# A gated cross-attention and expert layer on one core: a reordered front, and a last stretch in two banks

## The chip, the cores and the metric

The kernel runs on one NeuronCore of a Trainium2 chip. A core has five engines that run their own instruction lists and meet only at semaphores: TensorE (PE, matrix products into the eight PSUM banks), VectorE (DVE), ScalarE (ACT), GpSimd (POOL) and SyncE (SP, which issues DMAs). The metric is the device time of one execution in microseconds; a change is judged by the median of repeated runs of both kernels on the same chip.

## The reference

Two batches of 512 tokens, width 128. A cross-attention with a gate, then a layer of eight experts of which each token uses two, again with a gate, both on a layer norm of the running sum:

```
x = x + tanh(g_xattn) * attention(layernorm(x), ctx)          # 77 keys, one head, softmax
s = layernorm(x) @ gate_w.T                                   # 8 scores a token
p = softmax of the two best scores, 0 for the other six experts
h = silu(layernorm(x) @ w1[e]) * (layernorm(x) @ w2[e])       # hidden 256, every expert e
y = sum over e of p[e] * (h @ w3[e])
x = x + tanh(g_ffn) * y
```

All of it is in 32-bit numbers, so no bit of the products may be lost: an operand is split into a high part, which the matrix engine takes at full rate, and the low part that is left, and a product is three matrix instructions (high by high, low by high, high by low).

## The kernel before

The order is written out by hand: each engine has one list, and the semaphores in it say what it waits for. Nothing is scheduled by a planner.

**Front.** Scores of a batch are four tiles of 128 tokens by 77 keys, in PSUM. For each tile DVE scales the scores by the layer norm (`sim_tile`) and finds the maximum (`top_tiles`), ACT takes the exponential and its sum (`exps`), PE transposes it, ACT copies it back (`exp_columns`), PE multiplies with the values (`attend`), and DVE adds the result, times `e_scale`, to x (`residual_tile`). Then comes the second layer norm: statistics (`part_stats`), `variances`, the power -1/2 on POOL (`power`), the normalised rows (`normalise_half`, tile `x_n` in the profile), transposed by PE and split by ACT (`x2_high`) and DVE (`x2_low`). Batch 0 does this by halves of two tiles. From the gate scores DVE finds the best two (`best_two`, ending in `diff`), their places (`places`, ending in `hot`) and the probabilities (`probabilities`: two `p`, then `pr`, `prob_pair`, `prob`, `prob_pair`).

**Steps.** A step s is one half expert (128 hidden columns) of one batch; there are 32. PE makes `H1` and `H2` (`up`, six matrix instructions of 512 columns, in three pairs of banks), ACT makes `silu`, DVE makes `glu` = silu by H2 (`glu_step`), and some steps later `hid` = glu by probability (`hidden_step`; `hid_done(s)` says how many are made by step s). ACT rounds that to `hid_hi`, POOL subtracts to `hid_lo` (`low_part`), and eight steps after its `up` PE adds the step's product into the bank `Y` of its batch (`down`, three matrix instructions). Heads of the weights are split just in time: ACT `w_high(h)` and POOL `w_low(h)`, in batch 0 beside the steps. POOL does them in the order of its list, `w_low(2)` to `w_low(10)`, then the power for batch 1, then `w_low(11)` and `low_part(0)`.

**End.** After step 31 PE has eight `down` left. The low part of step 30 (`LOW_BY_VECTOR`) is DVE's, the others POOL's. Step 31 is added by halves of tokens; each half is then copied by ACT, transposed by PE, added to x by DVE and written out.

Of the kernel before, what the change touches and what calls it, by code (L numbers as in the profile page):

```python
# [11 lines left out]
P = 128  # L12
B = 2
# [24 lines left out]
LAST = (STEPS - 1) % RING  # L38
LOW_BY_VECTOR = STEPS - 2
# [25 lines left out]
def build(nc, x, params_a, params_q, params_b, weights, out, scratch):  # L65
# [3 lines left out]
    with ExitStack() as ctx:  # L69
# [17 lines left out]
        zeros_r = sb("zeros_r", [P, TOK], F32R)  # L87
# [50 lines left out]
        y_col = x_col  # L138
        y_out = x2_n
# [15 lines left out]
        ps_sim = [[PB[1], Y[0]], [Y[1], Y[1]]]  # L155
        ps_e = [[PB[0], H1[0]], [Y[1], Y[1]]]
        ps_o = [[H1[1], H2[0]], [Y[1], Y[1]]]
        ps_x2 = [[PB[1], PB[0]], [Y[1], Y[1]]]
        ps_gate, ps_prob = [Y[0], Y[1]], [Y[0], Y[1]]
        ps_fin = [Y[0], H1[0], H2[0]]  # L160

        def tile_of(banks, b, i, n=D):
            return tiles(banks[b][i // 2], n)[:, i]
# [33 lines left out]
        def _(sp):  # L197
            sp.dma_start(x_in[:, 0], x_rows[0]).then_inc(s_x[0], 16)
            sp.dma_start(par_q[:], params_q).then_inc(s_par_q, 16)
            sp.dma_start(x_in[:, 1], x_rows[1]).then_inc(s_x[1], 16)  # L200
            for q, n in enumerate(PIECES):
                if q == 1:
                    sp.wait_ge(s_par_b, 16)
                h = sum(PIECES[:q])
                sp.dma_start(w_raw[:, h:h + n], weights[:, h:h + n]).then_inc(s_w[q], 16)
# [8 lines left out]
            for half, rows in enumerate(HALF_TILES):  # L214
                sp.wait_ge(s_fin, 2 + half)
# [4 lines left out]
        def _(pool):  # L220
# [60 lines left out]
        def _(act):  # L281
            act.dma_start(par_a[:], params_a).then_inc(s_par_a, 16)
            act.dma_start(par_b[:], params_b).then_inc(s_par_b, 16)
# [17 lines left out]
            def exp_columns(b, k, cols):  # L301
                act.wait_ge(s_et, k + 1)
                act.activation(e_col[:, b, cols], ps_e[b][k % 2][0:J, cols], ACT.Copy).then_inc(s_ec, 1)

            def x2_high(b, k, cols):
                act.wait_ge(s_x2t, k + 1)
                act.activation(x2_hi[:, b, cols], ps_x2[b][k % 2][:, cols], ACT.Copy).then_inc(s_xhi, 1)  # L307
# [25 lines left out]
            x_columns(1)  # L333
            act.wait_ge(s_par_b, 16)
            act.activation(gates[:], par_b[:, C_GX:C_GX + 2], ACT.Tanh).then_inc(s_gates, 1)
            w_high(0)
            exps(0, 0, 1)
            exps(0, 1, 2)
            exps(0, 2, 3)
            exp_columns(0, 0, HALF_COLS[0])  # L340
            exps(0, 3, 4)
            w_high(1)
            exp_columns(0, 1, HALF_COLS[1])
            exps(1, 0, T + 1)
# [21 lines left out]
            for s in range(STEPS):  # L366
# [31 lines left out]
            for half, cols in enumerate(HALF_COLS):  # L398
                if half == 0:
                    act.wait_ge(s_y, STEPS + 1)  # L400
                act.activation(y_col[:, 1, cols], Y[1][:, cols], ACT.Copy).then_inc(s_yc, 1)

        @block.vector
        def _(dve):
# [46 lines left out]
            def residual_half(half):  # L451
                first = 2 * half
                dve.wait_ge(s_o, half + 1)
                all_noted()
                residual_tile(0, first)
                residual_tile(0, first + 1)

            def half_variances(half):
                first = 2 * half
                dve.wait_ge(s_chain, links[0] - 1)  # L460
                part_stats(B, first, x2[:, 0, first])
                dve.wait_ge(s_chain, links[0] - 1)
                part_stats(B, first + 1, x2[:, 0, first + 1])
                variances(B, HALF_TILES[half])

            def normalise_half(half):
                dve.wait_ge(s_rstd, 3 + half)
# [5 lines left out]
            def x2_low(b, k, cols):  # L473
                dve.wait_ge(s_xhi, k + 1)
                dve.tensor_tensor(x2_lo[:, b, cols], ps_x2[b][k % 2][:, cols], x2_hi[:, b, cols].bitcast(F32),
# [54 lines left out]
            dve.wait_ge(s_x[0], 16)  # L530
            for i in range(T):
                part_stats(0, i, x_in[:, 0, i])
# [3 lines left out]
                                     op0=ALU.mult, op1=ALU.add).then_inc(s_wq, 1)  # L536
            dve.wait_ge(s_const, 4)
# [4 lines left out]
            variances(1, all_tiles)  # L542
# [17 lines left out]
            dve.wait_ge(s_rstd, 2)  # L560
            dve.wait_ge(s_sim, 3)
# [3 lines left out]
            dve.wait_ge(s_gates, 1)  # L565
# [6 lines left out]
            all_noted()  # L572
            half_variances(1)
# [307 lines left out]
```

## Time and profile before

| | |
|---|---|
| median of 3 runs | 99.17 us (99.07 to 99.33) |
| the profiled execution | 99.61 us, of which its span is 97.8 us |
| busy share of the span | PE 91%, DVE 67%, POOL 65%, ACT 62% |
| chain of waits | PE 72%, DVE 13%, POOL 6%, nothing that the profile shows 4% |
| granted TensorE clock | 1.00 of full speed in every slice |

The page's chain of waits is followed back from the last instruction: at each instruction to the one that released it, or to the one before it on its engine. An engine that stands in it at a time is the one that a change at that time has to speed up. In the timelines a row is one instruction, or several alike in a row (x2); the bracket at its end says how long the engine was idle before it and who ended that. Instructions of one engine can overlap by some hundredths of a microsecond, so the step from one start to the next is a little shorter than the duration.

### The profile page before, as it was taken

What the parts mean: (1) busy time and instruction counts of PE and PEld (TensorE: products, weight loads), DVE (VectorE), ACT (ScalarE), POOL (GpSimd) and SP (SyncE); (2) the same over time, 40 slices, a digit from 0 to 9 for tenths busy, and PEclk for the clock granted to TensorE, in tenths of its full rate; (3) what the DMA queues carried; (4) which work ended last, traced back from release to release, by engine and by line L of the source; (5) the groups of instructions that cost most, each with busy time, mean ns of one, the idle gap of its engine ahead of it and who ended that gap; (6) DMA issues with size and microseconds to landing.
All of it is one profiled execution on the core that took longest, in us unless ns stands there. A gap on an engine that the chain in (4) does not pass through costs nothing.

```text
span 97.8 us, 1450 instructions
## 1 busy us (share of the span) xinstructions
PE 89.1 (91%) x421; PEld 71.0 (73%) x421; DVE 65.9 (67%) x184; ACT 60.6 (62%) x131; POOL 64.0 (65%) x68
## 2 busy tenths in 40 slices
PE   4999797995999899999999999999999999999760
PEld 3788465975887568888888788888888888885540
DVE  3485889299999955584798565967754966578020
ACT  3238891977684999381656375577994865787020
POOL 6656443968542999997555555579697557469800
PEclk9999999999999999999999999999999999999999
DMA  2989950000000000000000004990000020000003
GB/s 43 341 243 373 420 219 8 0 7 0 0 0 0 3 0 0 0 0 0 0 7 0 0 10 142 348 369 2 0 0 7 0 107 0 0 0 3 0 0 107
DMA packets 2472, 6.75 MB, mean 69 GB/s; under 512 B 280, under 2 KB 920, under 8 KB 2464
## 3 DMA queue, kind: packets, MB, share of 16 engines
q1 hardware_dynamic: 2176, 6.37, 18.1%
q10 hardware_dynamic: 288, 0.28, 0.9%
q8 instruction: 3, 0.05, 0.2%
q14 instruction: 5, 0.04, 0.1%
HBM read 6.11 MB, written 0.54 MB: 68 GB/s over the span
## 4 chain that ended last, share of the span: by engine, by line
PE 72%; DVE 13%; POOL 6%; issue 4%; ACT 2%; DVEq 0%
PE H1a L683 10%; PE H2a L683 9%; PE H1b L683 8%; PE H2b L683 8%; PE Ya L713 4%; PE Yb L713 4%; PE Ya L717 4%; PE Ya L715 4%; DVE glu L517 4%; PE Yb L717 4%; PE Yb L715 4%; POOL hid_lo L249 3%; PE Ya L640 3%; POOL rstd L238 2%; DVE x L448 2%
## 5 line engine op out<-in xcount | busy, mean ns | idle before, releaser
L249 POOL TENSOR_TENSOR hid_lo<-hid,hid_hi 128x512 fp32r<-128x512 f32 x31 | 40.2, 1310 | 15.7 <-ACT hid_hi L364 15.6
L364 ACT ACTIVATE hid_hi<-hid 128x512 fp32r<-128x512 f32 x32 | 19.6, 623 | 1.1 <-DVE hid L527 1.1
L243 POOL TENSOR_TENSOR w_lo<-w_raw,w_hi 128x384 fp32r<-128x384 f32 x16 | 16.0, 1012 | 5.3 <-ACT w_hi L290 4.5
L517 DVE TENSOR_TENSOR glu<-silu,H2a 128x512 f32<-128x512 f32 x16 | 11.0, 686 | 10.8 <-ACT silu L358 10.6
L358 ACT ACTIVATE silu<-H1a 128x512 f32<-128x512 f32 x16 | 9.5, 595 | 10.9 <-PE H1a L683 10.8
L517 DVE TENSOR_TENSOR glu<-silu,H2b 128x512 f32<-128x512 f32 x15 | 10.3, 685 | 6.5 <-ACT silu L358 6.5
L358 ACT ACTIVATE silu<-H1b 128x512 f32<-128x512 f32 x15 | 8.9, 597 | 9.1 <-PE H1b L683 9.1
L527 DVE TENSOR_TENSOR hid<-glu,PBa 128x512 f32<-128x512 f32 x16 | 10.8, 682 | 0.0
L527 DVE TENSOR_TENSOR hid<-glu,PBb 128x512 f32<-128x512 f32 x16 | 10.6, 680 | 0.0
L238 POOL TENSOR_TENSOR rstd<-var_eps,minus_half 128x4 f32<-128x4 f32 (+1 forms) x5 | 4.5, 895 | 6.1 <-DVE var_eps L429 6.1
L290 ACT ACTIVATE w_hi<-w_raw 128x384 fp32r<-128x384 f32 x16 | 7.9, 514 | 0.0
L683 PE MATMUL H1a<-x_hi,w_hi 128*128 128x512 f32 (+1 forms) x17 | 7.0, 413 | 0.6 <-ACT x_hi L307 0.6
L713 PE MATMUL Yb<-hid_hi,w_hi 128*128 128x512 f32 (+1 forms) x17 | 6.7, 393 | 0.9 <-POOL hid_lo L249 0.7
L713 PE MATMUL Ya<-hid_hi,w_hi 128*128 128x512 f32 x16 | 6.5, 408 | 0.2 <-POOL hid_lo L249 0.2
L683 PE MATMUL H1b<-x_hi,w_hi 128*128 128x512 f32 (+1 forms) x16 | 6.3, 393 | 0.4 <-DVE glu L517 0.4
L683 PE MATMUL H1a<-x_lo,w_hi 128*128 128x512 f32 (+1 forms) x17 | 6.6, 387 | 0.0
L717 PE MATMUL Yb<-hid_hi,w_lo 128*128 128x512 f32 (+1 forms) x17 | 6.5, 382 | 0.0
L683 PE MATMUL H1a<-x_hi,w_lo 128*128 128x512 f32 (+1 forms) x17 | 6.5, 381 | 0.0
L683 PE MATMUL H2a<-x_hi,w_hi 128*128 128x512 f32 (+1 forms) x17 | 6.5, 380 | 0.0
L715 PE MATMUL Yb<-hid_lo,w_hi 128*128 128x512 f32 (+1 forms) x17 | 6.4, 379 | 0.0
L683 PE MATMUL H2a<-x_hi,w_lo 128*128 128x512 f32 (+1 forms) x17 | 6.4, 378 | 0.0
L683 PE MATMUL H2a<-x_lo,w_hi 128*128 128x512 f32 (+1 forms) x17 | 6.4, 377 | 0.0
(183 smaller groups left out, 203.9 us busy)
## 6 DMA issues: line engine op xcount, KB each, us to landing
w_raw<-weights SPq DMA_DIRECT2D x3, 768.0 KB, 8.3
spread<-scratch SPq DMA_DIRECT2D x4, 512.0 KB, 5.2
w_raw<-weights SPq DMA_DIRECT2D x2, 384.0 KB, 4.8
x_in<-x SPq DMA_DIRECT2D x2, 256.0 KB, 3.5
out<-x_n SPq DMA_DIRECT2D x1, 256.0 KB, 2.0
out<-x_n SPq DMA_DIRECT2D x2, 128.0 KB, 1.8
par_a<-params_a ACTq DMA_DIRECT2D x1, 142.0 KB, 3.3
par_b<-params_b ACTq DMA_DIRECT2D x1, 133.0 KB, 3.4
```

Of the source, the lines that this page charges most:

```text
L238: pool.tensor_tensor(out=rstd[:, batch, which_tiles], in0=var_eps[:, batch, which_tiles], in1=minus_half[:, which_tiles], op=ALU.pow).then ...
L243: pool.tensor_tensor(out=w_lo[:, h], in0=w_raw[:, h], in1=w_hi[:, h], op=ALU.subtract).then_inc(s_wlo, 1)
L249: pool.tensor_tensor(out=hid_lo[:, s % RING], in0=hid[:, s % SHORT], in1=hid_hi[:, s % RING], op=ALU.subtract).then_inc(s_hlo, 1)
L290: act.activation(w_hi[:, h], w_raw[:, h], ACT.Copy).then_inc(s_whi, 1)
L358: act.activation(silu[:, s % SHORT], H1[bank_of(s)][:], ACT.Silu).then_inc(s_silu, 1)
L364: act.activation(hid_hi[:, s % RING], hid[:, s % SHORT], ACT.Copy).then_inc(s_hhi, 1)
L517: dve.tensor_tensor(glu[:, s % RING], silu[:, s % SHORT], H2[bank_of(s)][:], ALU.mult).then_inc(s_glu, 1)
L527: dve.tensor_tensor(hid[:, s % SHORT], glu[:, s % RING], PB[s // 2 % 2][:], ALU.mult).then_inc(s_hid, 1)
L683: return pe.matmul(bank_[:, cols], weights_, x_part[:, b, cols], start=start, stop=stop, skip_group_check=True)
L713: pe.matmul(Y[b][:, cols], w_hi[:, h, w3], hid_hi[:, s % RING, cols], start=h == 0, stop=False, skip_group_check=True)
L715: pe.matmul(Y[b][:, cols], w_hi[:, h, w3], hid_lo[:, s % RING, cols], start=False, stop=False, skip_group_check=True)
L717: pe.matmul(Y[b][:, cols], w_lo[:, h, w3], hid_hi[:, s % RING, cols], start=False, stop=True, skip_group_check=True).then_inc(s_y, 1)
```

## The change

The front is put in another order. Each tile of batch 0's scores and of its attention result has a bank of its own, with a semaphore step per tile. DVE computes `e_scale` for two tiles as soon as their exponentials are there, adds their residual and takes their variance; then the first layer norm's variance of batch 1 (`variances(1)`), and only then the other two tiles. Batch 1's scores, `sim_tile(1, ...)`, come later on DVE, and on POOL `power` for them comes behind the one for batch 0's first half. On ACT `exp_columns` of batch 1 moves from step 1 to step 0, in front of the tanh of `diff` (`gap`); `x_columns(0)` moves behind `a_col`. On PE the keys' product goes ahead of the transposes of x, and the six products that only keep the engine running before the second layer norm become one and two. The `par_b` transfer moves from ACT's queue to SP's, and the second weight transfer waits for batch 1's x.

The end: from step 27 on `hid` is made one step earlier, the low part that DVE makes is that of step 31, and the last four steps are added by halves of tokens: first halves into `Y` as before, second halves into a bank of their own (`ps_rest`). All four tiles of `Y` are transposed and added to x while the last of the second halves is still going on; what is left then is two tiles of `ps_rest`.

```
+SPLIT = 4
-LOW_BY_VECTOR = STEPS - 2
+LOW_BY_VECTOR = STEPS - 1
...
-    return late.get(s, min(s - 2, STEPS) if s < STEPS else STEPS)
+    return late.get(s, s - 2 if s < 27 else s - 1)
...
             power(0, 0, slice(0, T))
-            power(1, 1, slice(0, T))
             w_low(0)
+            w_low(1)
...
-            w_low(1)
-            power(2, 2, HALF_TILES[0])
+            power(1, 2, HALF_TILES[0])
+            power(2, 1, slice(0, T))
             power(3, 2, HALF_TILES[1])
...
             act.activation(k_col[:], ps_k[:, 0:B * J], ACT.Identity, bias=par_a[:, C_BK:C_BK + 1]).then_inc(s_k, 1)
-            x_columns(0)
             act.wait_ge(s_aps, 1)
             act.activation(a_col[:], ps_a[:, 0:B * J], ACT.Copy, scale=SCALE).then_inc(s_a, 1)
+            x_columns(0)
...
                 if s == 0:
+                    exp_columns(1, 3, 0, T)
                     gap(0)
                 if 6 + s < HALVES:
                     w_high(6 + s)
-                if s == 1:
-                    exp_columns(1, 2, slice(0, TOK))
...
+            act.wait_ge(s_y, STEPS - SPLIT + 1)
+            act.activation(y_col[:, 1], Y[1][:], ACT.Copy).then_inc(s_yc, 1)
+            act.wait_ge(s_yt, 1)
+            act.wait_ge(s_y, STEPS - SPLIT + 2)
+            act.activation(y_rest[:, HALF_COLS[1]], ps_rest[:, HALF_COLS[1]], ACT.Copy).then_inc(s_yc, 1)
...
-            dve.wait_ge(s_exp, T)
-            scales(0, all_tiles)
-            residual_half(0)
-            half_variances(0)
-            residual_half(1)
-            normalise_half(0)
...
+            dve.wait_ge(s_exp, 2)
+            scales(0, HALF_TILES[0])
+            all_noted()
+            dve.wait_ge(s_o, 1)
+            residual_tile(0, 0)
+            dve.wait_ge(s_o, 2)
+            residual_tile(0, 1)
...
+            variances(B, HALF_TILES[0])
+            variances(1, all_tiles)
+            dve.wait_ge(s_exp, T)
+            scales(0, HALF_TILES[1])
+            all_noted()
+            dve.wait_ge(s_o, 3)
+            residual_tile(0, 2)
+            residual_tile(0, 3)
+            normalise_half(0)
...
-            keep_warm(6, PB[0])
+            keep_warm(2, PB[0])
...
+            for s in range(STEPS - SPLIT, STEPS):
+                last = down(s, HALF_COLS[0])
+            last.then_inc(s_y, 1)
+            pe.wait_ge(s_glu, STEPS)
+            for s in range(STEPS - SPLIT, STEPS):
+                last = down(s, HALF_COLS[1], rest=True)
+                if s == STEPS - 2:
+                    y_transposes(1, y_col[:, 1], slice(0, T))
+            last.then_inc(s_y, 1)
+            y_transposes(2, y_rest, HALF_TILES[1])
```

Three places in the lists of instructions. First DVE in the front, from the variance of batch 0's first two tiles to the normalised rows of its last two; before, it reads (`x` from H2a is the residual of tiles 2 and 3, `x_n` the normalised rows, `sim` from Yb the scores of batch 1):

```order
L429 TENSOR_TENSOR var_eps<-moments,eps 128x2
L448 SCALAR_TENSOR_TENSOR x<-H2a,e_scale,x_in 128x128 x2
L469 SCALAR_TENSOR_TENSOR x_n<-x,moments,rstd 128x128 x2
L422 BN_STATS stats<-x 128x6 x2
L427 BN_AGGR moments<-stats 128x2 x2
L429 TENSOR_TENSOR var_eps<-moments,eps 128x2
L433 SCALAR_TENSOR_TENSOR sim<-Yb,rstd,c_all 128x77 x2
L475 TENSOR_TENSOR x_lo<-PBb,x_hi 128x256
L469 SCALAR_TENSOR_TENSOR x_n<-x,moments,rstd 128x128 x2
```

Now, the same stretch's first part:

```order
L435 TENSOR_TENSOR var_eps<-moments,eps 128x2
L433 BN_AGGR moments<-stats 128x2 x4
L435 TENSOR_TENSOR var_eps<-moments,eps 128x4
L449 RECIPROCAL e_inv<-e_sum 128x2
L450 TENSOR_TENSOR e_scale<-e_inv,gates 128x2
L454 SCALAR_TENSOR_TENSOR x<-Ya,e_scale,x_in 128x128
L454 SCALAR_TENSOR_TENSOR x<-H2b,e_scale,x_in 128x128
L460 SCALAR_TENSOR_TENSOR x_n<-x,moments,rstd 128x128 x2
```

and its last part:

```order
L435 TENSOR_TENSOR var_eps<-moments,eps 128x2
L466 TENSOR_TENSOR x_lo<-PBb,x_hi 128x256
L439 SCALAR_TENSOR_TENSOR sim<-Yb,rstd,c_all 128x77 x2
L444 TENSOR_REDUCE top<-sim 128x2
L460 SCALAR_TENSOR_TENSOR x_n<-x,moments,rstd 128x128 x2
```

Between the first variance and the first normalised rows stand batch 1's four aggregations and their variance, the reciprocal and `e_scale` of tiles 2 and 3, where two residual products stood alone; and the scores and maxima of batch 1 stand ahead of the last normalised rows.

Second, ACT from the first `silu` on (`half_tanh` is the tanh of `diff`, `w_hi` the split of a head of weights). Before:

```order
L358 ACTIVATE silu<-H1a 128x512
L311 ACTIVATE half_tanh<-diff 128x4
L290 ACTIVATE w_hi<-w_raw 128x384
L358 ACTIVATE silu<-H1b 128x512
L290 ACTIVATE w_hi<-w_raw 128x384
L303 ACTIVATE e_col<-Yb 77x512
L358 ACTIVATE silu<-PBa 128x512
L290 ACTIVATE w_hi<-w_raw 128x384
L358 ACTIVATE silu<-H1a 128x512
L290 ACTIVATE w_hi<-w_raw 128x384
```

Now:

```order
L364 ACTIVATE silu<-H1a 128x512
L307 ACTIVATE e_col<-Yb 77x512
L315 ACTIVATE half_tanh<-diff 128x4
L293 ACTIVATE w_hi<-w_raw 128x384
L364 ACTIVATE silu<-H1b 128x512
L293 ACTIVATE w_hi<-w_raw 128x384
L364 ACTIVATE silu<-PBa 128x512
L293 ACTIVATE w_hi<-w_raw 128x384
L364 ACTIVATE silu<-H1a 128x512
L293 ACTIVATE w_hi<-w_raw 128x384
```

The copy `e_col` of batch 1 has moved from behind the second `w_hi` to in front of `half_tanh`.

Third, the end of PE's list, from the last half step that it adds. Before (`x_col` is the copy of the sum that is transposed):

```order
L713 MATMUL Yb<-hid_hi,w_hi 128x256
L715 MATMUL Yb<-hid_lo,w_hi 128x256
L717 MATMUL Yb<-hid_hi,w_lo 128x256
L723 MATMUL H1a<-ident,x_col 128x128 x2
L723 MATMUL H2a<-ident,x_col 128x128 x2
```

Now, from the second half of step 30:

```order
L726 MATMUL H1b<-hid_hi,w_hi 128x256
L728 MATMUL H1b<-hid_lo,w_hi 128x256
L730 MATMUL H1b<-hid_hi,w_lo 128x256
L736 MATMUL H2b<-ident,x_col 128x128 x4
L726 MATMUL H1b<-hid_hi,w_hi 128x256
L728 MATMUL H1b<-hid_lo,w_hi 128x256
L730 MATMUL H1b<-hid_hi,w_lo 128x256
L736 MATMUL H1a<-ident,x_col 128x128 x2
```

The transposes of the first bank's four tiles now stand before the last three products, and only two transposes behind them.

## Rows read from the trace of the kernel before

**Rows 1.** the head of the page and its part 1

```profile
span 97.8 us, 1450 instructions
...
PE 89.1 (91%) x421; PEld 71.0 (73%) x421; DVE 65.9 (67%) x184; ACT 60.6 (62%) x131; POOL 64.0 (65%) x68
```

**Rows 2.** the chain of waits, first 36 us: start us, us, what

```profile
7.77 0.64 PE PBb L649 x4
...
10.45 0.38 ACT e_col L303
...
10.83 0.35 ACT e_row L298 x2
...
11.75 0.61 DVE x L448 x2
...
13.07 0.17 DVE var_eps L429
...
14.07 0.36 DVE x_n L469
...
20.92 0.68 DVE glu L517
...
30.88 0.17 DVE var_eps L429
...
34.43 0.50 PE Ya L713
```

**Rows 3.** timeline of DVE: start us, us, instruction, idle before and releaser

```profile
8.55 0.50 DVE L433 SCALAR_TENSOR_TENSOR sim<-PBb,rstd,c_all 128x77 f32<-128x77 f32 x2 [1.43 <-PE PBb L649]
...
15.47 0.50 DVE L433 SCALAR_TENSOR_TENSOR sim<-Yb,rstd,c_all 128x77 f32<-128x77 f32 x2
...
16.38 0.61 DVE L469 SCALAR_TENSOR_TENSOR x_n<-x,moments,rstd 128x128 f32<-128x128 f32 x2
...
16.91 0.31 DVE L438 TENSOR_REDUCE top<-sim 128x2 f32<-128x154 f32 x1
...
20.14 0.86 DVE L485 TENSOR_TENSOR diff<-best 128x4 f32<-128x4 f32 x1
...
22.18 0.62 DVE L491 TENSOR_TENSOR hot<-number,which 128x64 f32<-128x64 f32 x1
...
23.33 0.51 DVE L498 SCALAR_TENSOR_TENSOR p<-half_tanh,half_gate 128x4 f32<-128x4 f32 x2
...
24.14 0.92 DVE L504 TENSOR_TENSOR prob_pair<-pr 128x32 fp32r<-128x32 f32 x1
...
26.70 0.40 DVE L444 TENSOR_TENSOR e_scale<-e_inv,gates 128x4 f32<-128x4 f32 x1
```

**Rows 4.** timeline of POOL, same columns

```profile
13.31 0.73 POOL L238 TENSOR_TENSOR rstd<-var_eps,minus_half 128x2 f32<-128x2 f32 x1 [0.65 <-DVE var_eps L429]
...
17.07 3.90 POOL L243 TENSOR_TENSOR w_lo<-w_raw,w_hi 128x384 fp32r<-128x384 f32 x4 [0.73 <-DVE x_n L469]
...
21.73 1.96 POOL L243 TENSOR_TENSOR w_lo<-w_raw,w_hi 128x384 fp32r<-128x384 f32 x2 [0.76 <-ACT w_hi L290]
...
24.00 1.01 POOL L243 TENSOR_TENSOR w_lo<-w_raw,w_hi 128x384 fp32r<-128x384 f32 x1 [0.31 <-ACT w_hi L290]
```

**Rows 5.** timeline of ACT, same columns

```profile
22.45 0.58 ACT L303 ACTIVATE e_col<-Yb 77x512 f32<-77x512 f32 x1
```

**Rows 6.** line L485 alone: shortest, median, longest ns of its two instructions

```profile
L485 DVE TENSOR_TENSOR diff<-best x2: 166/512/857, 20.1 to 49.0; 128x4 f32<-128x4 f32 x2
```

**Rows 7.** the chain of waits, last stretch

```profile
89.67 1.74 POOL hid_lo L249
...
91.45 0.50 PE Yb L713
...
93.87 0.39 ACT x_col L401
```

**Rows 8.** timeline of DVE, the last instruction

```profile
95.12 0.41 DVE L633 TENSOR_TENSOR x_n<-x,H2a 128x256 f32<-128x256 f32 x1
```

More of the change, by code:

```diff
@@ L299, in exps, with exp_columns @@
                                accum_out=e_sum[:, b, i:i + 1]).then_inc(s_exp, 1)
-            def exp_columns(b, k, cols):
+            def exp_columns(b, k, first, n):
+                cols = slice(first * P, (first + n) * P)
                 act.wait_ge(s_et, k + 1)
-                act.activation(e_col[:, b, cols], ps_e[b][k % 2][0:J, cols], ACT.Copy).then_inc(s_ec, 1)
+                act.activation(e_col[:, b, cols], ps_e[b][first][0:J, cols], ACT.Copy).then_inc(s_ec, 1)
             def x2_high(b, k, cols):
                 act.wait_ge(s_x2t, k + 1)
-                act.activation(x2_hi[:, b, cols], ps_x2[b][k % 2][:, cols], ACT.Copy).then_inc(s_xhi, 1)
+                act.activation(x2_hi[:, b, cols], ps_x2[b][2 * k % T][:, cols], ACT.Copy).then_inc(s_xhi, 1)
             def gap(b):
@@ L449, in residual_tile @@
                                               in1=x_in[:, b, i], op0=ALU.mult, op1=ALU.add))
[L451 to L464, printed above, removed]
             def normalise_half(half):
[L467 removed]
+                dve.wait_ge(s_rstd, 2 + 2 * half)
                 for i in range(2 * half, 2 * half + 2):
@@ L536, in _ @@
                                      op0=ALU.mult, op1=ALU.add).then_inc(s_wq, 1)
+            dve.wait_ge(s_x[0], 16)
+            for i in range(T):
+                part_stats(0, i, x_in[:, 0, i])
             dve.wait_ge(s_const, 4)
@@ L629, in _ @@
                               ALU.subtract).then_inc(s_hlo_v, 1)
-            for half, rows in enumerate(HALF_TILES):
-                dve.wait_ge(s_yt, 2 + half)
-                dve.tensor_tensor(y_out[:, 1, rows], x2[:, 1, rows], tiles(ps_fin[1 + half])[:, rows],
-                                  ALU.add).then_inc(s_fin, 1)
+            dve.wait_ge(s_yt, 2)
+            for rows in HALF_TILES:
+                dve.tensor_tensor(y_out[:, 1, rows], x2[:, 1, rows], tiles(ps_fin[1])[:, rows], ALU.add).then_inc(s_fin, 1)
+            dve.wait_ge(s_yt, 3)
+            dve.wait_ge(s_fin, 3)
+            dve.tensor_tensor(y_out[:, 1, rows], y_out[:, 1, rows], tiles(ps_fin[2])[:, rows], ALU.add).then_inc(s_fin, 1)
         @block.tensor
@@ L704, in spread, with down @@
                 pe.matmul(PB[g % 2][:], pick[:, g], prob_col[:], start=True, stop=True).then_inc(s_pb, 1)
-            def down(s, cols=slice(0, TOK)):
+            def down(s, cols=slice(0, TOK), rest=False):
                 b, h = divmod(s, HALVES)
+                bank_ = ps_rest if rest else Y[b]
+                first = s == STEPS - SPLIT if rest else h == 0
                 w3 = slice(2 * P, 3 * P)
@@ L711, in down, with y_transposes @@
                 else:
-                    pe.wait_ge(s_hlo, s + 1 - (s > LOW_BY_VECTOR))
-                pe.matmul(Y[b][:, cols], w_hi[:, h, w3], hid_hi[:, s % RING, cols], start=h == 0, stop=False,
+                    pe.wait_ge(s_hlo, s + 1)
+                pe.matmul(bank_[:, cols], w_hi[:, h, w3], hid_hi[:, s % RING, cols], start=first, stop=False,
                           skip_group_check=True)
-                pe.matmul(Y[b][:, cols], w_hi[:, h, w3], hid_lo[:, s % RING, cols], start=False, stop=False,
+                pe.matmul(bank_[:, cols], w_hi[:, h, w3], hid_lo[:, s % RING, cols], start=False, stop=False,
                           skip_group_check=True)
-                pe.matmul(Y[b][:, cols], w_lo[:, h, w3], hid_hi[:, s % RING, cols], start=False, stop=True,
-                          skip_group_check=True).then_inc(s_y, 1)
-            def y_transposes(k, b, rows):
+                return pe.matmul(bank_[:, cols], w_lo[:, h, w3], hid_hi[:, s % RING, cols], start=False, stop=True,
+                                 skip_group_check=True)
+            def y_transposes(k, columns, rows):
                 pe.wait_ge(s_yc, k + 1)
                 for i in range(rows.start, rows.stop):
-                    last = pe.transpose(tiles(ps_fin[k])[:, i], y_col[:, b, i * P:(i + 1) * P], ident[:])
+                    last = pe.transpose(tiles(ps_fin[k])[:, i], columns[:, i * P:(i + 1) * P], ident[:])
                 last.then_inc(s_yt, 1)
@@ L749, in _, with exp_transpose_0 @@
             last.then_inc(s_vps, 1)
+            def exp_transpose_0(i):
+                pe.wait_ge(s_exp, i + 1)
+                return exp_transpose(0, i)
+            exp_transpose_0(0).then_inc(s_et, 1)
+            exp_transpose_0(1).then_inc(s_et, 1)
+            pe.wait_ge(s_v, 1)
+            for i in range(2):
+                pe.wait_ge(s_ec, i + 1)
+                attend(0, i).then_inc(s_o, 1)
+            exp_transpose_0(2)
+            exp_transpose_0(3).then_inc(s_et, 1)
+            pe.wait_ge(s_ec, 3)
+            attend(0, 2)
+            attend(0, 3).then_inc(s_o, 1)
+            keep_warm(2, PB[0])
             pe.wait_ge(s_xc, 2)
@@ L836, in _ @@
                 if s == 25:
-                    y_transposes(0, 0, slice(0, T))
-            for s in range(STEPS - DOWN_LAG, STEPS - 1):
-                down(s)
-            for cols in HALF_COLS:
-                down(STEPS - 1, cols)
-            for half, rows in enumerate(HALF_TILES):
-                y_transposes(1 + half, 1, rows)
+                    y_transposes(0, y_col[:, 0], slice(0, T))
+            for s in range(STEPS - DOWN_LAG, STEPS - SPLIT):
+                down(s).then_inc(s_y, 1)
+            for s in range(STEPS - SPLIT, STEPS):
[8 more added lines that the diff above has]
+            y_transposes(2, y_rest, HALF_TILES[1])
 def kernel(x, ctx_1024, g_xattn, g_ffn, L0_xattn_Wq, L0_xattn_bq, L0_xattn_Wk, L0_xattn_bk, L0_xattn_Wv,
```

109 lines of the change are left out of this document (49 added, 60 removed).

## The prediction

> **What bounds the kernel now.** I read the head of the page and its part 1 first [rows 1]: PE is busy for 89.1 of 97.8 us, so what can be won lies in the few stretches where PE waits. Where they are is read from the chain of waits [rows 2, 7]. From 34.43 to 89.6 us the chain is PE alone, one matrix instruction behind the other, and neither part of the change touches the order there. Up to 34.43 the chain runs through DVE: the residual of the first two tiles at 11.75, the variance at 13.07, the normalised rows at 14.07, the first glu at 20.92, batch 1's variance at 30.88; then three POOL instructions, and the first `down` at 34.43 [rows 2]. At the end PE stands still until POOL's low part of step 29, which ends at 91.41, and then runs out with a copy, transposes and sums [rows 7, 8]. So the change is worth what it does to the start of the first `down`, and what it does behind 89.67.
>
> DVE's own timeline [rows 3] shows a second thing. `diff` of batch 0 takes 0.86 us, and the same instruction of batch 1 takes 0.17 [rows 6]. It begins at 20.14 and ends at 21.0, where POOL's four `w_lo` end (17.07 + 3.90 = 20.97, [rows 4]). `hot` (22.18, 0.62 long) ends at 22.80, and half of POOL's pair from 21.73 is 22.71. `p` (23.33) is through at 23.84, after that pair's end at 23.69. `prob_pair` (24.14, 0.92 long) ends at 25.06, and the next `w_lo` at 25.01. All of these read both operands from SBUF, as `w_lo` does; `glu`, with one operand in PSUM, shows nothing of it. So a small DVE instruction of this kind that starts while POOL subtracts stands until POOL's instruction ends.
>
> **The front, step by step.** All sums are differences against the profiled execution (99.61 us: its span of 97.8 and 1.8 around it), and I add the difference to the median of 99.17, which lies 0.44 lower.
>
> *First scores to first variance.* PE's key product moves ahead of the transposes, which brings `a_col` earlier by up to 0.75 us; but the copy of x's columns (512 wide, as the 0.58 of [rows 5]) now stands behind `a_col`, so the scores, at 7.77 before [rows 2], start near 7.6. DVE now waits for one tile instead of two, that is for two of the four instructions in 0.64 us: with the 0.15 the first `sim`, at 8.55 [rows 3], comes 0.4 earlier. Before, `e_scale` waited for the fourth exponential (the pair from 10.83, 0.35 long, [rows 2]), and the residual began at 11.75. Now it waits for the second. The path of one tile behind that is a transpose of 0.3, a copy (the one of two tiles took 0.38, [rows 2]) and a product of 0.4 with the lags between; that puts the residual at 10.6, 1.1 earlier. The variance behind it goes with it: 13.07 becomes 11.95. From below this is 0.4 (only the scores), from above 1.3; I take 1.1.
>
> *Variance to normalised rows.* Before, 1.00 us passed, of which POOL's power took 0.73 [rows 4], and the two residuals lay beside it. Now DVE has a queue there: four aggregations (0.4), a variance (0.17), a reciprocal and `e_scale` (0.2 each), two residuals (0.61) and the small steps between: 1.58. The power is hidden by it, and x_n starts at 13.53 instead of 14.07: 0.54 are left.
>
> *To the last normalised rows.* 14.07 to 16.38 was 2.31 [rows 2, 3]. Now batch 1's two `sim` (0.42 from start to start) and their maximum (0.31) stand in front, and power is no longer last: 2.57 by the same steps. 0.28 is left: x_n of tiles 2 and 3 at 16.10.
>
> *To the first glu.* The four `w_lo` follow that x_n as before (17.07 was 0.69 behind it), `diff` comes 3.8 behind it, as before, and stands until they end. The table load on ACT falls a little later against it and still ends in front. So glu(0) stays 4.54 behind: 20.64, 0.28 earlier.
>
> *Places and probabilities.* From glu(0) to batch 1's variance DVE's queue is full, so what counts there is how long it stands for POOL. Before, against some 0.17 to 0.2 for the bare instruction [rows 6]: `hot` 0.45, `p` 0.3, `prob_pair` 0.75, `e_scale` (0.40 at 26.70, [rows 3]) 0.23; 1.75 in all. `pr` got through because POOL was idle for 0.31 in front of the `w_lo` of 24.00, waiting for ACT's `w_hi` [rows 4]. That `w_hi` was late because the copy `e_col` (0.58, [rows 5]) and a silu stood in front of it. Now `e_col` goes in front of the tanh, where ACT would wait for `diff` anyway. It delays the next `w_lo` by 0.1 and brings the one after the following forward by 0.4, and since PE's product with `e_col` is earlier too, the one behind that by over 1 us. POOL then has three or four `w_lo` without a hole, from 1.9 to 4.9 us behind glu(0), just where the chain of dependent instructions lies. Each of `hot` (0.64), `p` (0.37), `pr` (0.7) and `prob_pair` (0.65) then meets one; `e_scale` meets none. That is 2.35 us, 0.6 to 0.7 more than before; I take 0.69. The bounds: no more than one stands, 1.1 us less than before; or one more of the chain stands for a whole `w_lo`, 1.0 to 1.3 more than I take.
>
> *Edits at nothing.* The `par_b` transfer on SP and the later second weight transfer: nobody needs `par_b` until the gates and the values' product, and `w_hi(2)` stands behind eight other ACT instructions; if that cover fails, ACT waits and the split of heads 2 to 4 slides under x_n, which is idle time there. The fewer products that only keep PE running: between the attention product and x_n PE waits anyway, and batch 1's scores, moved there, fill part of it. If the clock, 1.00 in every slice of the page, fell for it, the first half steps would run at half speed: up to 2 us, which I give 3 in 100 and put with the slow rivals.
>
> **The end.** `hid` one step earlier brings `hid_hi` and so POOL's low parts one forward: POOL now does step 27 before the last stretch and 28, 29, 30 in it. The vector's low part, of step 31 now, becomes ready at the same 89.4 as that of step 30 before, waits for POOL's boundary at 89.67 and pushes POOL's next by 0.44, as before: POOL's 1.74 at 89.67 [rows 7] is now step 30, so it ends at 91.41 as well. Before, PE then had steps 29 to 31, 2.4 us to the copy at 93.87. Now it has left: first halves of 30 and 31 (six instructions of 0.12), second halves of 28 to 30 (nine), four transposes (0.35) and three more: 2.8 us to the copy, at 94.26. The 512-column copy of the first bank (0.59) lies beside the second halves. After the copy of 0.39 come two transposes and one sum instead of two, at 95.15 to 95.56; before, the last sum was 95.12 to 95.53 [rows 8]. The end gives 0.04 away. From below: had POOL's low part not been pushed, 0.4 won; from above, with ACT's first copy late, 0.3 lost.
>
> The sum: -0.28 + 0.69 + 0.04 = +0.45. **I forecast 99.6 us**, a little slower.
>
> **What the skill says of POOL's lock.** The rows show instructions that stand for `w_lo` [rows 3, 4, 6]. The Trainium skill, "SBUF — State Buffer", section "Who interferes with whom", states it as a rule: a VectorE instruction with two SBUF inputs and a GpSimd instruction that reads SBUF exclude each other, and the later one blocks until the first is done. By that rule the trace agrees for the subtractions (0.86 against 0.17 us). The rule makes no exception for the power -1/2, and no row here has a DVE instruction of this kind starting beside a power; if it holds there, it is the second rival below.
>
> **The rivals.**
> *The chain finds holes in POOL's list.* The front's 0.28 stays, and of the four stalls one or two go, because the `w_lo` are done sooner than DVE comes to them. For it: ACT and PE get ahead by up to an us there. Against it: it needs POOL to be through 4 us behind glu(0). One stall less than before is 99.17 - 0.28 + 0.04 - 0.45 = 98.5. This is the case on the other side.
> *Power holds the port as the subtraction does.* `var_eps` of batch 1 starts 0.49 behind the first variance, while POOL's power (0.24 to 0.97 behind it) runs; it ends at 1.0, releases the four-column power for batch 1, and `e_scale` at 1.22 stands until that ends at 2.1. x_n then comes 2.76 behind the variance instead of 1.58, and all later work with it: +1.18, 100.8 us. For it: power reads SBUF too. Against it: it reads four columns, a hundredth of `w_lo`'s 384, in the same time.
> *One more stall in the chain.* If the second `p` doesn't pass together with the first, it waits for a whole `w_lo` and moves `pr` and `prob_pair` behind the next ones: +1.3, 100.9 us.
>
> **How the numbers follow.** Forecast 0.34 (its own range 99.2 to 100.1), holes 0.36, power 0.20, one more stall or the clock 0.10. A measurement of this kernel can tell about 0.3%, 0.3 us, from no change. Of the first rival 0.30 lies under 98.87 and 0.06 within it; of the forecast 0.10 lies within and 0.24 above; the last two are slower. So faster 0.30, same 0.16, slower 0.54. The range 98.4 to 101.0 leaves out a tenth at each side.
>
> **What would show it.** In the changed profile: the first variance of two columns near 11.95, x_n near 13.5 and its second pair near 16.1 (near 14.7 and 17.3 if power holds the port, with `var_eps` and `e_scale` far over 0.17 us); glu(0) near 20.6; `pr` and `prob_pair` each near 0.9 us instead of one of them; first `down` near 34.8; the last low part of POOL ending 2 us behind PE's last full step, and the last sum about 0.05 later against it. The forecast is wrong if the small instructions behind glu(0) take together less than 2.5 us, or if the first `down` moves by more than 0.7 us either way.

## The result, and the profile after

The changed kernel takes 100.53 us in the median (100.40 to 104.28, 4 runs) against 99.12 (98.95 to 99.33, 4 runs) for the kernel before on the same chip; the ratio is 1.0137 with a 95% interval of 1.0108 to 1.0166. It is 1.41 us slower; 99.6 was forecast. The run of 104.28, at a granted clock of 0.933 over its whole span, is left out of the ratio, as executions like it are in every ratio below, but not out of the medians; without it the median is 100.45, 1.33 us above. The profiled execution took 100.45 us, with a span of 98.7.

The head of the page and its part 1, which answer to [rows 1]:

```profile
span 98.7 us, 1472 instructions
...
PE 88.7 (90%) x429; PEld 71.3 (72%) x429; DVE 67.8 (69%) x187; ACT 60.8 (62%) x132; POOL 63.8 (65%) x68
```

PE is as busy as before, DVE 1.9 us more (67.8 against 65.9) with three instructions more; most of that is no work, since an instruction that stands (has started and waits for POOL, as the rows below show) is counted as busy.

The chain of waits, first 36 us (start us, us, what), against [rows 2]:

```profile
7.25 0.46 PE PBb L660 x2
...
10.41 0.61 DVE x L454 x2
...
11.73 0.16 DVE var_eps L435
...
13.29 0.52 DVE x_n L460 x2
...
20.29 0.67 DVE glu L508
...
22.86 1.30 DVE p L489 x2
...
31.73 0.17 DVE var_eps L435
```

Up to the first `glu`, called glu(0), everything comes earlier: the residual by 1.34 us, the variance by 1.34, x_n by 0.86 (its timeline row below against 14.07), `glu` by 0.63. Batch 1's variance, 30.88 before, is 0.85 later. So 1.48 us are lost between 20.29 and 31.73. DVE's timeline, in the same columns as [rows 3, 8]:

```profile
12.21 0.16 DVE L435 TENSOR_TENSOR var_eps<-moments,eps 128x4 f32<-128x4 f32 x1
...
12.49 0.16 DVE L450 TENSOR_TENSOR e_scale<-e_inv,gates 128x2 f32<-128x2 f32 x1
...
13.21 0.61 DVE L460 SCALAR_TENSOR_TENSOR x_n<-x,moments,rstd 128x128 f32<-128x128 f32 x2
...
15.75 0.60 DVE L460 SCALAR_TENSOR_TENSOR x_n<-x,moments,rstd 128x128 f32<-128x128 f32 x2
...
19.49 0.87 DVE L476 TENSOR_TENSOR diff<-best 128x4 f32<-128x4 f32 x1
...
21.56 0.70 DVE L482 TENSOR_TENSOR hot<-number,which 128x64 f32<-128x64 f32 x1
...
22.78 1.37 DVE L489 SCALAR_TENSOR_TENSOR p<-half_tanh,half_gate 128x4 f32<-128x4 f32 x2
...
24.18 1.00 DVE L493 TENSOR_TENSOR pr<-hot,p 128x64 f32<-128x64 f32 x1
...
25.55 0.91 DVE L498 TENSOR_TENSOR prob_pair<-prob,prob_pair 128x32 fp32r<-128x32 f32 x1
...
27.78 0.16 DVE L450 TENSOR_TENSOR e_scale<-e_inv,gates 128x4 f32<-128x4 f32 x1
...
96.12 0.42 DVE L644 TENSOR_TENSOR x_n<-x_n,H1a 128x256 f32<-128x256 f32 x1 [0.58 <-PE H1a L736]
```

POOL's, against [rows 4]:

```profile
11.98 1.71 POOL L242 TENSOR_TENSOR rstd<-var_eps,minus_half 128x2 f32<-128x2 f32 x2 [1.68 <-DVE var_eps L435]
...
16.43 3.92 POOL L247 TENSOR_TENSOR w_lo<-w_raw,w_hi 128x384 fp32r<-128x384 f32 x4 [0.97 <-DVE x_n L460]
21.18 3.93 POOL L247 TENSOR_TENSOR w_lo<-w_raw,w_hi 128x384 fp32r<-128x384 f32 x4 [0.83 <-ACT w_hi L293]
25.42 0.99 POOL L247 TENSOR_TENSOR w_lo<-w_raw,w_hi 128x384 fp32r<-128x384 f32 x1 [0.32 <-ACT w_hi L293]
...
88.00 4.22 POOL L253 TENSOR_TENSOR hid_lo<-hid,hid_hi 128x512 fp32r<-128x512 f32 x3 [0.79 <-ACT hid_hi L370]
```

And ACT's, against [rows 5], with the last copy:

```profile
20.00 0.59 ACT L307 ACTIVATE e_col<-Yb 77x512 f32<-77x512 f32 x1
...
20.59 0.51 ACT L293 ACTIVATE w_hi<-w_raw 128x384 fp32r<-128x384 f32 x1
...
95.20 0.38 ACT L407 ACTIVATE x_col<-H1b 128x256 f32<-128x256 f32 x1 [1.33 <-PE H1b L730]
```

POOL's four `w_lo` from 21.18 follow each other without a hole; their boundaries, by the quarter of 3.93, are 22.16, 23.15, 24.13 and 25.11. The pair of `p` from 22.78 passes the boundary of 23.15 and ends at the next (22.78 + 1.37 = 24.15), and `pr` (24.18 + 1.00 = 25.18) ends just behind the last. Before, the same place was two `w_lo`, a wait for ACT's `w_hi`, and one more [rows 4]. What PE pays for it stands in its timeline, in the first two rows:

```profile
26.52 0.66 PE L685 MATMUL Ya<-ident,prob_pair 128*128 128x128 f32 x4 [1.54 <-DVE prob_pair L498]
...
27.80 0.47 PE L694 MATMUL H1a<-x_hi,w_hi 128*128 128x512 f32 x1 [0.63 <-DVE glu L508]
...
35.26 0.50 PE L726 MATMUL Ya<-hid_hi,w_hi 128*128 128x512 f32 x1 [0.19 <-POOL hid_lo L253]
...
92.27 0.38 PE L726 MATMUL Yb<-hid_hi,w_hi 128*128 128x256 f32 x1 [1.05 <-POOL hid_lo L253]
```

Before, PE waited there once, 1.07 us for the copy `e_col`, which the change brought forward; 1.54 + 0.63 is 1.10 us more:

```profile
23.08 1.16 PE L656 MATMUL Yb<-v_row,e_col 77*128 77x128 f32 x8 [1.07 <-ACT e_col L303]
```

Stretch by stretch, the two profiled executions differ so: glu(0) 0.63 earlier; glu(0) to the first `down` 35.26 - 20.29 = 14.97 against 34.43 - 20.92 = 13.51, 1.46 more; first `down` to the start of the last sum 60.86 against 60.69, 0.17 more; from there to the end of the span 0.10 less, of spans given to a tenth. That is 0.90, the difference of the spans (0.84 of the profiled executions' times). The rest of the 1.41 is where these executions lie: that of before 0.49 above the median of its four runs, that of the changed kernel 0.08 below.

What the front wins lies ahead of the first `sim`. That starts at 8.55 in [rows 3] and at 8.37, 7.92 and 8.37 in the profiles of the second, fifth and sixth experiments below, which have the old front, and at 7.43 to 7.84 in the ten profiles with the new one. From it to glu(0) the old front takes 12.35 to 12.38 us (before, second, fifth) and the new one 12.42 to 12.46 (the changed kernel, third and ninth to twelfth): behind the first `sim` the new order wins nothing. Why the old front's start moves is not shown as a whole; in its four profiles PE's four transposes of batch 1's x, ahead of the scores, took 1.12, 1.06, 0.66 and 1.06 us in this order, all at a granted clock of 1.00, and the one with 0.66 is the one that starts at 7.92.

### The profile page after: what moved, and what is told of

Its sections match the earlier page's. It is cut to its first block, busy times and chain, and to the rows that moved or that the text cites. A ratio compares the mean times of both kernels' runs of the same rounds, so it can differ in the third digit from the quotient of the medians.

```text
span 98.7 us, 1472 instructions
## 1 busy us (share of the span) xinstructions
PE 88.7 (90%) x429; PEld 71.3 (72%) x429; DVE 67.8 (69%) x187; ACT 60.8 (62%) x132; POOL 63.8 (65%) x68
## 4 chain that ended last, share of the span: by engine, by line
POOL 39%; issue 24%; DVE 18%; PE 9%; DMA 3%; POOLq 2%; ACT 1%; DVEq 0%; ACTq 0%
POOL hid_lo L253 33%; POOL w_lo L247 5%; DVE glu L508 4%; DMA par_a<-params_a 3%; DVE x L454 2%; POOLq L69 2%; DVE stats L428 2%; DVE sim L439 1%; DVE p L489 1%; DVE moments L433 1%; DVE pr L493 1%; POOL rstd L242 1%; PE H1a L743 1%; DVE top L444 1%; PE PBa L656 1%
## 5 line engine op out<-in xcount | busy, mean ns | idle before, releaser
L726 PE MATMUL Yb<-hid_hi,w_hi 128*128 128x512 f32 (+1 forms) x16 | 6.0, 377 | 1.0 <-POOL hid_lo L253 1.0
L730 PE MATMUL Ya<-hid_hi,w_lo 128*128 128x512 f32 x16 | 6.3, 396 | 0.0
L728 PE MATMUL Ya<-hid_lo,w_hi 128*128 128x512 f32 x16 | 6.3, 393 | 0.0
```

The costliest lines, as they stand in the source:

```text
L726: pe.matmul(bank_[:, cols], w_hi[:, h, w3], hid_hi[:, s % RING, cols], start=first, stop=False, skip_group_check=True)
L728: pe.matmul(bank_[:, cols], w_hi[:, h, w3], hid_lo[:, s % RING, cols], start=False, stop=False, skip_group_check=True)
L730: return pe.matmul(bank_[:, cols], w_lo[:, h, w3], hid_hi[:, s % RING, cols], start=False, stop=True, skip_group_check=True)
```

## The experiments

Theory A: the loss is the row of DVE's small instructions that stand behind POOL's `w_lo`, since `e_col` was moved to step 0. Rival B: the new end loses it. Rival C: the new front loses it as such, by its order or by what PE then waits for. Each experiment was timed in five rounds beside the kernel before (median 99.28 us for the first four, 99.32 for the fifth to eighth, 99.36 for the last two timed); two kernels were run once more for their traces.

**First: new front, old end.** All the edits of the change but those of the end.

```diff
-LOW_BY_VECTOR = STEPS - 1
+LOW_BY_VECTOR = STEPS - 2
-    return late.get(s, s - 2 if s < 27 else s - 1)
+    return late.get(s, min(s - 2, STEPS) if s < STEPS else STEPS)
```

(and the old `down`, transposes, copies and sums behind them)

> The changed kernel with the end of the kernel before (down parts, hidden parts, low part 30 on VectorE, the last copies and sums). Theory A (the time is lost where VectorE's two-operand instructions of steps 0 and 1 stand behind POOL's w_lo; the end costs 0.2 us): 100.3 us, between 100.1 and 100.5; first down at about 35.3 us. Rival B (the new end loses it, the front gains 0.6): 98.4 to 98.9 us. Rival C (the order of the front itself is slower): 100.3 us, as A.

Measured: 100.64 us, ratio 1.0106 (1.0056 to 1.0155): as slow without the new end, so B falls. The profiled execution, of 102.13 us, had a mean clock of 0.966 and is read under the eighth to tenth; the twelfth is the same kernel at 0.999, with its first `down` at 35.23 (35.3 expected).

**Second: old front, new end.** The other half of the diff, on the kernel before.

> The kernel before with the new end alone. Theory A: 99.3 us (before plus 0.2, between 99.1 and 99.5), resume of the last downs to the last sum 3.85 us against 3.67. Rival B: 100.3 us or more. Rival C: 99.1 to 99.3 us.

Measured: 99.25 us, ratio 0.9995 (0.9965 to 1.0024). PE's start after its wait for POOL's last low part lies 3.84 us ahead of the last sum (3.67 before). The end is worth nothing that shows.

**Third: `e_col` back in step 1.** On the changed kernel:

```diff
                 if s == 0:
-                    exp_columns(1, 3, 0, T)
                     gap(0)
                 if 6 + s < HALVES:
                     w_high(6 + s)
+                if s == 1:
+                    exp_columns(1, 3, 0, T)
```

> The changed kernel with the copy of the second batch's exponentials (e_col) back in step 1 on ScalarE, behind w_high(7). Theory A: POOL's run of w_lo 6 to 9 gets holes again, since w_high(8) comes 0.6 us later and w_high(6) 0.5 us earlier; hot, the two p and pr then wait about 1.6 us less in all, and the kernel takes 99.2 to 100.0 us. Rival B and C: 100.3 to 100.8 us, no gain (the copy moves 2 us later, and the first batch-1 sum has 5 us of slack).

Measured: 98.80 us, ratio 0.9962 (0.9934 to 0.9990): 1.73 below the changed kernel, more than expected, and 0.4% faster than the kernel before. In the profiles 1.48 of that is the stretch from glu(0) to the first `down`, and 0.33 that this one's first `sim` starts earlier, at 7.51. POOL's timeline has its holes again,

```profile
20.75 1.96 POOL L247 TENSOR_TENSOR w_lo<-w_raw,w_hi 128x384 fp32r<-128x384 f32 x2 [0.75 <-ACT w_hi L293]
23.01 1.02 POOL L247 TENSOR_TENSOR w_lo<-w_raw,w_hi 128x384 fp32r<-128x384 f32 x1 [0.31 <-ACT w_hi L293]
25.08 1.02 POOL L247 TENSOR_TENSOR w_lo<-w_raw,w_hi 128x384 fp32r<-128x384 f32 x1 [1.05 <-ACT w_hi L293]
```

and in DVE's both `p` and `pr` go through the hole of 22.71 to 23.01:

```profile
22.34 0.51 DVE L490 SCALAR_TENSOR_TENSOR p<-half_tanh,half_gate 128x4 f32<-128x4 f32 x2
22.89 0.23 DVE L494 TENSOR_TENSOR pr<-hot,p 128x64 f32<-128x64 f32 x1
23.15 0.92 DVE L496 TENSOR_TENSOR prob_pair<-pr 128x32 fp32r<-128x32 f32 x1
```

These are the durations of [rows 3], and glu(0) to the first `down` is 33.43 - 19.94 = 13.49 us, as before. With the rest of the new front in place, C falls too.

**Fourth: `w_lo` held.** On the changed kernel, POOL's list:

```diff
             for h in range(2, 11):
+                if h == 5:
+                    pool.wait_ge(s_pp, 1)
                 w_low(h)
```

> The changed kernel with one wait more on POOL: w_lo 5 and later stay back until the probabilities' second half (prob_pair) is written, so that no subtraction of POOL runs beside diff, hot, p, pr and prob_pair. Theory A: diff 0.17, hot 0.1 to 0.2, p 0.15 each, pr 0.2, prob_pair 0.2 us; prob_pair ends near 23 us instead of 26.4; PE no longer waits 1.54 us for it nor 0.63 and 0.60 us for glu; 97.8 us (97.2 to 98.4). Rival B: the front gains the same, so also 97.8. Rival C (the durations are not POOL's doing, or w_lo that starts later is what PE then waits for): diff, hot and p keep 0.7 to 1.4 us, or up(5) to up(10) wait for w_lo; 100.0 to 101.5 us.

Measured: 97.95 us, ratio 0.9857 (0.9820 to 0.9894). With POOL idle from 19.38 to 23.47, DVE's timeline shows what each instruction takes by itself:

```profile
19.49 0.17 DVE L478 TENSOR_TENSOR diff<-best 128x4 f32<-128x4 f32 x1
...
21.34 0.23 DVE L484 TENSOR_TENSOR hot<-number,which 128x64 f32<-128x64 f32 x1
...
22.22 0.35 DVE L491 SCALAR_TENSOR_TENSOR p<-half_tanh,half_gate 128x4 f32<-128x4 f32 x2
22.61 0.23 DVE L495 TENSOR_TENSOR pr<-hot,p 128x64 f32<-128x64 f32 x1
...
23.19 0.19 DVE L500 TENSOR_TENSOR prob_pair<-prob,prob_pair 128x32 fp32r<-128x32 f32 x1
...
24.70 0.77 DVE L452 TENSOR_TENSOR e_scale<-e_inv,gates 128x4 f32<-128x4 f32 x1
```

One stall comes in their place, `e_scale` behind a held `w_lo`, 0.6 us. PE waits neither for `prob_pair` nor for a `w_lo`, and for `glu` only once, 0.59 us at 30.77; the first `down` starts at 32.80. The cause is shown from this side too: leave the front as it is, keep POOL quiet, and the loss is gone.

**Fifth: the move alone.** On the kernel before:

```diff
                 if s == 0:
+                    exp_columns(1, 2, slice(0, TOK))
                     gap(0)
-                if s == 1:
-                    exp_columns(1, 2, slice(0, TOK))
```

> The kernel before with one part of the change alone: e_col of the second batch in step 0 on ScalarE, ahead of the tanh. Theory A (this move closes the holes in POOL's run of w_lo, and VectorE's two-operand instructions then stand behind it): p 1.4, pr 1.0 and the second prob_pair 0.9 us, first down some 1.0 us later than 34.43; 100.0 us (99.7 to 100.5). Rival C (the move only takes effect together with the earlier front): 99.0 to 99.4 us, the durations of before (hot 0.62, p 0.51 for two, one prob_pair 0.92).

Measured: 100.54 us, ratio 1.0137 (1.0091 to 1.0184): the changed kernel's time from one moved copy, just above the range expected. Its POOL has the row without a hole, and its DVE the same durations:

```profile
21.16 3.93 POOL L243 TENSOR_TENSOR w_lo<-w_raw,w_hi 128x384 fp32r<-128x384 f32 x4 [0.83 <-ACT w_hi L290]
```

```profile
22.77 1.37 DVE L497 SCALAR_TENSOR_TENSOR p<-half_tanh,half_gate 128x4 f32<-128x4 f32 x2
24.18 1.00 DVE L501 TENSOR_TENSOR pr<-hot,p 128x64 f32<-128x64 f32 x1
```

glu(0) to the first `down` is 35.25 - 20.27 = 14.98 us. So that stretch takes 13.5 us in three kernels with `e_col` in step 1 (before, second, third) and 15.0 in those with it in step 0 (the changed one, this one, and the ninth, tenth and twelfth below), whatever front and end they have.

**Sixth: the wait of the fourth, on the kernel before.**

> The kernel before with the wait on POOL alone (w_lo 5 and later behind prob_pair). Theory A: its own smaller waits go (diff 0.7, hot 0.4, p 0.2, prob_pair 0.7 us), 98.3 us (97.9 to 98.7), and so 0.3 to 0.6 us above the changed kernel with the same wait (97.95), which is what the front alone is worth. Rival C: 99.1 us, or as low as 97.9 if the front is worth nothing.

Measured: 98.67 us, ratio 0.9922 (0.9891 to 0.9954), at the upper edge: here PE waits 0.38 us for `e_col`, and `glu` 0.90 for PE. With the wait in both, the whole change is worth 98.67 - 97.95 = 0.72 us, or 0.64 by the two ratios, which were taken on two chips. The fourth has neither of these two waits of PE and `glu`, so with POOL quiet the move to step 0 costs nothing that shows; what it wins by itself is not shown, since no run holds `w_lo` in the new front with `e_col` in step 1.

**Seventh: held, and another end.** The fourth, with low parts 30 and 31 on VectorE, and at the end of PE's list:

```diff
-            for s in range(STEPS - SPLIT, STEPS):
-                last = down(s, HALF_COLS[0])
-            last.then_inc(s_y, 1)
+            for s in range(STEPS - SPLIT, STEPS - 2):
+                down(s, HALF_COLS[0])
             pe.wait_ge(s_glu, STEPS)
-            for s in range(STEPS - SPLIT, STEPS):
+            for s in range(STEPS - SPLIT, STEPS - 2):
+                down(s, HALF_COLS[1], rest=True)
+            for s in range(STEPS - 2, STEPS):
+                last = down(s, HALF_COLS[0])
+            last.then_inc(s_y, 1)
+            for s in range(STEPS - 2, STEPS):
                 last = down(s, HALF_COLS[1], rest=True)
```

(the transposes follow behind the loops)

> The changed kernel with w_lo held, and another order at the end: low parts 30 and 31 on VectorE, and the second halves of 28 and 29 ahead of the first halves of 30 and 31, so that TensorE has work in the 1.05 us in which it waited for low part 30. Theory A: resume at once after 29, last sum 1.8 us earlier; 96.2 us (95.7 to 96.9). Rival (POOL's two last low parts and VectorE's two stand behind each other, and low part 31 is now last): 97.0 to 97.9 us.

Measured: 96.52 us, ratio 0.9709 (0.9675 to 0.9743), 2.8 us under the kernel before on the same chip and 4.0 under the changed kernel's median, far more than the intervals. What each of the two edits at the end is worth alone is not shown. The last sum comes 1.58 us earlier than in the fourth (93.69), where 1.8 were expected. In DVE's timeline the two low parts end at 88.92, and PE comes to them only at 89.0, with no wait:

```profile
86.83 2.09 DVE L638 TENSOR_TENSOR hid_lo<-hid,hid_hi 128x512 fp32r<-128x512 f32 x2
...
92.11 0.42 DVE L646 TENSOR_TENSOR x_n<-x_n,H1a 128x256 f32<-128x256 f32 x1
```

**Eighth to tenth: more passes over zeros.** In 6 of the first experiment's 7 executions the granted clock was under 0.99 in the mean; in its profile it is 0.50 (the level of 1.2 GHz) in these windows (us, length, busy time of PE, PEld, DVE, ACT, POOL, then PEclk, DMA share and GB/s):

```profile
12.00:14.00 2.00, 2.00 (x10) 1.81 (x9) 1.90 (x10) 0.99 (x3) 1.43 (x2) 0.50 1.02 427
14.00:16.00 2.00, 1.44 (x7) 1.06 (x7) 0.93 (x5) 0.38 (x1) 0.69 (x1) 0.50 0.25 101
```

It cost that execution about 1.7 us: its first `down` is at 36.91, against 35.23 in the twelfth. PE waited 0.47 us for `e_col` just ahead of the fall, and as long in the twelfth, where none followed.

The edit, on the seventh, the first and the changed kernel:

```diff
+            keep_warm(1, Y[0])
             pe.wait_ge(s_ec, 3)
...
             x2_transpose(0, 1).then_inc(s_x2t, 1)
+            keep_warm(1, PB[0])
```

> As the one before, with two more passes of TensorE over zeros in its idle time near 11.0 and 14.3 us. Theory: the time of undisturbed executions is the same within 0.3 us, and the granted clock is 1.00 in all of them, where the new front had 0.94 to 0.99 in part of its executions (0.50 from 12 to 18 us in the profile of the first experiment). Rival (the fall of the clock does not hang on those gaps): clocks between 0.94 and 0.99 appear again, or the passes cost 0.3 to 0.6 us.

> The first experiment (new front, old end) with two more passes of TensorE over zeros, near 11.0 and 14.3 us. Of its 7 executions without them, 6 had a granted clock of 0.949 to 0.983 and took up to 102.78 us. Theory (the new front leaves TensorE idle at these two places, and the clock then falls in part of the executions): 0.99 or more in all executions, 100.2 us (100.0 to 100.5). Rival (the fall has another cause): again half of the executions or more below 0.99.

> The changed kernel with the same two passes. Theory: no execution under 0.99, 100.4 us (100.2 to 100.7), so that the clock is no part of the 1.4 us that the comparison shows; the waits of hot, p, pr and prob_pair as in the changed kernel. Rival (part of the 1.4 us is the clock): 99.7 to 100.1 us.

Measured: eighth 96.51 us (0.9715, 0.9685 to 0.9745), clocks 0.996 to 1.00 in six executions; ninth 100.28 us (1.0112, 1.0062 to 1.0162), four of six under 0.99; tenth 100.38 us (1.0100, 1.0061 to 1.0139), four of seven under 0.99, with the changed kernel's waits (`p` 1.38, `pr` 1.00, `prob_pair` 0.92). The theory on the idle places falls. The eighth shows nothing: the seventh fell under 0.99 only once in six. But the clock does not make the slowdown: the tenth's executions at 0.998 to 1.00 took 100.25 to 100.45 us, 0.89 to 1.09 above the kernel before, and three at 0.983 took 100.27 to 100.49.

**Eleventh and twelfth: the clock in two more traces.** The changed kernel and the first experiment's, unchanged.

> The changed kernel once more, for one look at the granted clock: in 18 of 30 executions of the kernels in which TensorE waits 1.54 us for prob_pair and 0.63 us for glu the clock was below 0.99, in 2 of 49 of the ones without these waits. Theory (the fall follows on those waits): if this execution falls to 0.983, the granted clock is 0.50 for some 3.3 us between 26 and 34 us, and prob_pair, hot and p have the durations of before. Rival (the new front's first 15 us): the fall lies between 10 and 20 us, as in the first experiment's profile.

> The first experiment (new front, old end) once more, for one look at the granted clock; the same two theories with the same places as for the run before this one.

Measured: 100.20 us at 0.983, and 100.47 at 0.999 (no fall to be seen). In the eleventh's windows,

```profile
28.00:30.00 2.00, 2.00 (x7) 1.61 (x6) 1.97 (x7) 1.01 (x2) 0.00 (x0) 0.59 0.00 0
30.00:32.00 2.00, 2.00 (x6) 1.54 (x6) 1.93 (x9) 0.36 (x1) 0.45 (x1) 0.56 0.00 0
```

the fall lies behind PE's two waits (1.54 us before 26.10, 0.63 before 27.39 here), where the first theory put it; `hot`, `p` and `prob_pair` are as long as in the changed kernel. PE's timeline shows the price of one product, 0.43 us from start to start where it was 0.23:

```profile
27.93 0.39 PE L694 MATMUL H1a<-x_hi,w_lo 128*128 128x512 f32 x1
28.16 0.46 PE L694 MATMUL H2a<-x_hi,w_hi 128*128 128x512 f32 x1
28.41 0.63 PE L694 MATMUL H2a<-x_lo,w_hi 128*128 128x512 f32 x1
28.84 0.63 PE L694 MATMUL H2a<-x_hi,w_lo 128*128 128x512 f32 x1
```

glu(0) to the first `down` is 35.21 - 19.85 = 15.36 us there, 0.39 over the undisturbed 14.97; the time is not longer, since this execution's first `sim` starts at 7.43, 0.41 ahead of the changed kernel's.

## Why the prediction came out as it did

The sign and the mechanism were forecast, the size was not: +1.41 us measured, +0.45 forecast, above the forecast's own range of 99.2 to 100.1 and inside the whole one. The sign had only 0.54 against 0.30 for faster. By its own sign of being wrong the forecast failed: the first `down` moved by 35.26 - 34.43 = 0.83 us, more than 0.7.

*The front, -0.28.* Right in its steps, too small in the profiles: glu(0) at 20.29 for 20.64. Nearly all of that lies ahead of the first `sim`, which came 0.71 earlier where 0.4 was worked out; from it to glu(0) the new front takes 0.08 more (0.12 worked out). From the first variance, at 11.73 for 11.95, the steps were 1.48 to x_n for 1.58, 2.54 to the second x_n for 2.57, 4.54 to glu(0) for 4.54. How much of the 0.71 is the change is open, as the old front starts anywhere from 7.92 to 8.55; in time, the third experiment, with the new front, is 0.45 us under the second, with the old one, though the intervals of their ratios overlap.

*Places and probabilities, +0.69: the term that was mis-sized.* The row without a hole was foreseen, with its cause on ACT, and so was which instructions would meet it. Against the bare durations of the fourth experiment, `hot` stands 0.70 - 0.23 = 0.47 us (0.64 forecast), `pr` 0.77 (0.7), `prob_pair` 0.72 (0.65), `e_scale` none (none). The step that failed is `p`: 0.37 was put down for the pair, as if both went through at one boundary, as they had in [rows 3]; they stood 1.37 - 0.35 = 1.02. In the kernel before they had met a hole, from 23.69 to 24.00 in [rows 4], not only a boundary, and `pr` went through it too:

```profile
23.88 0.23 DVE L502 TENSOR_TENSOR pr<-hot,p 128x64 f32<-128x64 f32 x1
```

That is 0.65 us; another 0.23 is that before's stalls were summed too high, 1.75 for 1.52 (0.39, 0.16, 0.73 and 0.24 over bare durations). The small differences of the others take back 0.11. Measured, the term is +1.46.

*The end, +0.04.* About right: 0.17 more to the last sum, 0.10 less behind it (of spans given to a tenth), nothing in the second experiment's time. PE took 92.27 to 95.20, 2.93 us, from the last low part to the copy (2.8 forecast). PE's wait for POOL's last low part, 0.73 us before and 1.05 after, stands in the prediction as given; the seventh experiment shows that it could be filled with work.

*The rivals.* "One more stall in the chain" is what came, by its mechanism (the second `p` waits for a whole `w_lo`); it had 0.10, shared with the clock, and said 100.9 us. So the size that came was written down, as the least likely case. "Power holds the port" falls: `var_eps` at 12.21 and `e_scale` at 12.49 take 0.16 us each while POOL's powers run from 11.98 to 13.69. The exclusion in the Trainium skill, "SBUF — State Buffer", section "Who interferes with whom", would make a VectorE instruction with two SBUF inputs wait there, for a power reads SBUF too; the trace does not show it for the power (0.16 us), and shows it for the subtraction (`diff`, also of four columns, 0.87 beside a `w_lo` and 0.17 in the fourth experiment). "The chain finds holes" did not come here, but it is what the third experiment is: 98.80 us for its 98.5. A fallen clock does happen, as that small share allowed, but not for the reason given, the fewer products that keep PE running: two more of them did not stop it. It cost about 1.7 us in the first experiment's trace, 0.39 in the eleventh's stretch, and nothing that shows in the tenth's times.

## What to carry to other kernels

Before moving a small instruction on one engine, look at which queue its place was spacing out: here a 0.6 us copy on ACT kept a hole in POOL's list, and the hole let a chain of dependent DVE instructions through. In a chain, each link that needs two SBUF operands can meet a new POOL subtraction, so count one stall for each instruction unless a hole is certain. A bulk job with slack can be held until the short chain is through: one wait was worth 2.6 us in the changed kernel, more than half of it the loss itself, and 0.65 in the kernel before (99.32 to 98.67).

## What was not expected of the hardware

- POOL's power over 2 or 4 columns (0.7 to 1.0 us) didn't hold a DVE instruction beside it; POOL's subtraction over 384 columns (1.0 us) held `diff`, `hot`, `p`, `pr` and the second `prob_pair`.
- The two `p`, of which neither needs the other, each stood for a `w_lo` of their own (1.37 us for both) when POOL had the next one ready, and went through together (0.51) when it had not.
- In the timed kernels with PE's two waits at 25 to 28 us, the changed one and experiments 1, 5, 9 and 10, 18 of 30 executions had a granted clock under 0.99; in experiments 2, 3, 4, 6, 7 and 8, without them, 2 of 49, and of the kernel before, timed beside them, none of 47. That is a coincidence of the two, not a cause that was tested. One trace shows the fall to half just behind those waits; the first experiment's, from 12 to 18 us, shows another that is not explained.
